# Expert weights loaded from inside the slot loop, slot output and token tables made in TensorE tiles, expert results folded transposed

## What was changed

The first W1, Wg and W2 of expert 0 and W2 of expert 1 have places that are free during the slot loop, and are issued there, W2 of expert 1 in four parts. The later W2 loads are issued by ScalarE on its own queue, in runs of 8 KB in place of 2 KB. In the slot output, the value weights become the stationary operand, so that four heads write four groups of 32 rows of one bank, already turned; the bias and the slot query are added ahead of it. The experts' results are folded as columns and added on the chip to `o2T`, the turned slot output, and no longer pass through memory. In token attention the two blocks become one; keys stay dense, with the four heads of a chunk in four row groups of 32 that write to four banks; values are spread to 64 columns, with two halves of a bank written by two products; the scores of sequence 0 come between WK and VW, and the loads of sequence 1 wait for VW.

```diff
+                nc.tensor.matmul(G[2][:, :], ones[0:1, :], bias["o"][:, :], start=True, stop=False)
+                nc.tensor.matmul(G[2][:, :], every[:, :], sq[:, :], start=False, stop=True).then_inc(pe_step, 1)
...
+                dve.wait_ge(pe_step, KT + 5)
+                nc.vector.tensor_copy(o1[:, :], G[2][:, :])
...
-                with sp.Fori(0, B - 1) as b:
+                for b in range(B - 1):
                     sp.wait_ge(y_ready, b + 1)
                     sp.dma_start(xin[:, :, :], of(x_v, b + 1)).then_inc(x_in, 16)
+                    if b == 0:
+                        sp.dma_start(b2[:, :], I["L0_ffn_e_b2"]).then_inc(gains_in, 16)
+                        for n in range(B):
+                            sp.dma_start(e_gain[n * NS:(n + 1) * NS, :], I["L0_ffn_e_ln_g"]).then_inc(gains_in, 16)
+                            sp.dma_start(e_shift[n * NS:(n + 1) * NS, :], I["L0_ffn_e_ln_b"]).then_inc(gains_in, 16)
                     keep(b)
+                    if 1 <= b <= 4:
+                        load_w2_part(sp, second_w2, I["L0_ffn_e_W2"][1], b - 1, w2_in[1])
                 keep(B - 1)
                 sp.wait_ge(yn_lo_done, B)
                 sp.wait_ge(scored, B * 2)
-                load_w1(sp, first_w1, I["L0_ffn_e_W1"][0], first_w1_in)
+                load_w1(sp, first_w1, I["L0_ffn_e_W1"][0], w1_in[0])
+                sp.wait_ge(g_ready, B * PER + U_Z + 2)
+                load_w1(sp, first_wg, I["L0_ffn_e_Wg"][0], wg_in[0])
                 sp.wait_ge(yT_out, B * 32)
+                sp.wait_ge(g_ready, (B + 1) * PER)
+                load_w2(sp, first_w2, I["L0_ffn_e_W2"][0], w2_in[0])
...
+        pe2, dve2, act2 = (mem.sem(f"d2_{n}") for n in ("pe", "dve", "act"))
+        with nc.Block() as block:
+            @block.tensor
+            def _(pe):
+                for c in range(KT):
                     for k in range(KT):
-                        last = nc.tensor.transpose(G[1][:, k * P:(k + 1) * P], o_att[:, k * P:(k + 1) * P], ident[:, :])
...
-    sp.dma_start(w1[:, :, :].rearrange("p k n -> p (k n)"), src.rearrange("(p k) n -> p (k n)", k=KT)).then_inc(arrival, 16)
+                        for g in range(4):
+                            h = c * 4 + g
+                            last = nc.tensor.matmul(G[0][g * SD:(g + 1) * SD, c * P:(c + 1) * P], wv[:, k, h * SD:(h + 1) * SD],
+                                                    zT[:, k, h, :, :].rearrange("p b s -> p (b s)"), start=k == 0, stop=k == KT - 1)
+                last.then_inc(pe2, 1)
+                pe.wait_ge(dve2, 1)
+                for k in range(KT):
+                    last = nc.tensor.matmul(G[2][:, :], oT[:, k, :], wo[:, k, :], start=k == 0, stop=k == KT - 1)
+                last.then_inc(pe2, 1)
+                pe.wait_ge(dve2, 2)
+                pe.wait_ge(gains_in, (2 * B + 1) * 16)
+                for k in range(KT):
+                    nc.tensor.matmul(G[1][:, k * P:(k + 1) * P], o1[:, k * P:(k + 1) * P], ident[:, :], start=True, stop=False)
+                    last = nc.tensor.matmul(G[1][:, k * P:(k + 1) * P], b2[:, k * P:(k + 1) * P], every[:, :], start=False, stop=True)
...
+                pe.wait_ge(dve2, 4)
+                for k in range(KT):
+                    last = nc.tensor.transpose(G[3][:, k * P:(k + 1) * P], h_in[:, :].rearrange("r (p k) -> r k p", k=KT)[:, k, :], ident[:, :])
+                last.then_inc(pe2, 1)
...
+                act.wait_ge(dve2, 3)
+                nc.scalar.activation(sd[:, :], sd[:, :], ACT.Sqrt).then_inc(act2, 1)
+                act.wait_ge(pe2, 3)
+                nc.scalar.copy(o2T[:, :, :].rearrange("p k n -> p (k n)"), G[1][:, :])
+
...
+                dve.wait_ge(pe2, 1)
+                nc.vector.tensor_tensor(oT[:, :, :], G[0][:, :].rearrange("p (k n) -> p k n", k=KT),
+                                        bv_col[:, :].unsqueeze(2).to_broadcast([P, KT, P]), ALU.add).then_inc(dve2, 1)
+                dve.wait_ge(pe2, 2)
+                nc.vector.tensor_tensor(o1[:, :], G[2][:, :], o1[:, :], ALU.add).then_inc(dve2, 1)
+                nc.vector.drain()
+                nc.vector.bn_stats(stat1[:, :], o1[:, :])
+                nc.vector.drain()
+                nc.vector.bn_aggr(mv[:, :], stat1[:, :])
+                nc.vector.drain()
+                nc.vector.tensor_scalar(sd[:, :], mv[:, 1:2], EPS, None, ALU.add).then_inc(dve2, 1)
+                dve.wait_ge(gains_in, (2 * B + 1) * 16)
+                nc.vector.scalar_tensor_tensor(h_in[:, :], o1[:, :], mv[:, 0:1], e_gain[:, :], ALU.subtract, ALU.mult)
+                dve.wait_ge(act2, 1)
+                nc.vector.reciprocal(sd[:, :], sd[:, :])
+                nc.vector.drain()
+                nc.vector.scalar_tensor_tensor(h_in[:, :], h_in[:, :], sd[:, 0:1], e_shift[:, :], ALU.mult, ALU.add).then_inc(dve2, 1)
+                dve.wait_ge(pe2, 4)
+                for k in range(KT):
+                    nc.vector.tensor_copy(hT[:, k, :, :], G[3][:, k * P:(k + 1) * P].rearrange("p (b e) -> p e b", e=E))
...
+def load_w2(queue, w2, src, arrival):
+
+    queue.dma_start(w2[:, :, :].rearrange("p (q j) n -> p q (j n)", q=4),
+                    src.rearrange("(q p j) n -> p q (j n)", q=4, p=P)).then_inc(arrival, 16)
+
+
+def load_w2_part(queue, w2, src, q, arrival):
+
+    J = FF // 4 // P
+    queue.dma_start(w2[:, q * J:(q + 1) * J, :].rearrange("p j n -> p (j n)"),
+                    src[q * J * P:(q + 1) * J * P, :].rearrange("(p j) n -> p (j n)", p=P)).then_inc(arrival, 16)
...
+                sp.wait_ge(bias_turned, 2)
+                load_w1(sp, wg[1], I["L0_ffn_e_Wg"][1], wg_in[1])
                 with sp.Fori(1, E // 2) as turn:
                     for i in range(2):
-                        load(sp, turn * 2 + i, i, turn)
-                        store(turn * 2 + (i - 2))
-                store(E - 2)
+                        e = turn * 2 + i
+                        sp.wait_ge(u_ready, turn * 2 + (i - 1))
+                        load_w1(sp, w1[i], of(I["L0_ffn_e_W1"], e), w1_in[i])
+                        sp.wait_ge(g_ready, turn * 2 + (i - 1))
+                        load_w1(sp, wg[i], of(I["L0_ffn_e_Wg"], e), wg_in[i])
                 sp.wait_ge(g_ready, E - 1)
                 for i, n in enumerate("qkvo"):
                     sp.dma_start(lent[:, i, :, :] if n != "o" else c_wo[:, :, :],
                                  I[f"L0_ffn_c_W{n}"].rearrange("(k p) n -> p k n", p=P)).then_inc(wq_in if n == "q" else c_weights_in, 16)
-                for b in range(B):
-                    sp.dma_start(lent[b * NS:(b + 1) * NS, 3, 3, :], I["L0_ffn_e_b2"]).then_inc(b2_in, 16)
...
-                            last = nc.tensor.transpose(TB[n][:, j * P:(j + 1) * P], rows[n][:, j * P:(j + 1) * P], ident[:, :])
+                            last = nc.tensor.transpose(TB[n][:, j * P:(j + 1) * P], rows[n][:, j:C:J], ident[:, :])
...
-                    pe.wait_ge(w2_in[i], arrived(e, i))
+                    pe.wait_ge(w2_in[i], arrived(e, i) + 48 * i)
...
                     pe.wait_ge(y_done, e)
-                    nc.tensor.matmul(YS[0:B, :], fold[:, :], y_parts[:, :], start=True, stop=True).then_inc(folded, 1)
+                    for k in range(KT):
+                        last = nc.tensor.matmul(YS[:, k * B:(k + 1) * B], y_parts[:, k * P:(k + 1) * P], fold[:, :], start=True, stop=True)
...
                 def finish(e, i):
                     act.wait_ge(down_ready, e + 1)
-                    act.wait_ge(y_out, e * 16)
+                    act.wait_ge(folded, e)
                     nc.scalar.copy(y_parts[:, :], YB[:, :]).then_inc(parts_taken, 1)
 
...
                     start(e + 1, 1 - i)
                     finish(e, i)
+                    if not isinstance(e, int):
+                        load_w2(act, w2[i], of(I["L0_ffn_e_W2"], e + 2), w2_in[i])
...
                 def finish(e, i):
                     dve.wait_ge(folded, e + 1)
-                    nc.vector.tensor_copy(ys, YS[0:B, :]).then_inc(y_done, 1)
+                    slots = o2T[:, :, :].rearrange("p k (b e) -> p (k b) e", e=E)
+                    to = slots[:, :, e:e + 1] if isinstance(e, int) else slots[:, :, bass.ds(e, 1)]
+                    nc.vector.tensor_tensor(to, to, YS[:, 0:KT * B].unsqueeze(2), ALU.add).then_inc(y_done, 1)
...
+
+        spare = [*TB, *OB]
+        U_WQ, U_K, U_V, U_BK = 0, KT, KT + 1, KT + 2
+        U_WK = U_BK + CH
+        U_VW = U_WK + KT * CH
+        U_END = U_VW + B * HT
+        every_bank = [*spare, *SC]
+        bank_at = [(u - U_BK) % 8 if U_BK <= u < U_VW else u % len(spare) for u in range(U_END)]
+        of_bank = lambda u: every_bank[bank_at[u]]
...
 
+                for n in "kqv":
+                    sp.dma_start(bias[n][:, :], I[f"L0_ffn_c_b{n}"].rearrange("(k p) -> p k", p=P), allow_slow_non_contiguous=True).then_inc(c_small_in, 16)
```

(195 more changed lines are left out.)

169 lines of the change are left out of this document (27 added, 142 removed).

## The program it belongs to

```python
q = jnp.broadcast_to(slot_query, (Bx, NS, D))
o = q + _mha(q, x, x, d_Wq, d_bq, d_Wk, d_bk, d_Wv, d_bv, d_Wo, d_bo)        # slots read the tokens
os = o.reshape(Bx, E, S, D)                                                  # one slot of each sequence per expert
h = _layernorm(os, e_ln_g[None, :, None, :], e_ln_b[None, :, None, :])
u = jax.nn.silu(jnp.einsum('besd,edf->besf', h, e_W1) + e_b1[None, :, None, :])
g = jax.nn.silu(jnp.einsum('besd,edf->besf', h, e_Wg) + e_bg[None, :, None, :])
y = jnp.einsum('besf,efd->besd', u * g, e_W2) + e_b2[None, :, None, :]
o = o + y.reshape(Bx, NS, D)
out = _mha(x, o, o, c_Wq, c_bq, c_Wk, c_bk, c_Wv, c_bv, c_Wo, c_bo)          # tokens read the slots
...
x = x + jnp.tanh(g_ffn[0]) * _L0_ffn_ref(_layernorm(x, axis=-1), ...)
```

## Baseline

| | before |
|---|---|
| time, median of 3 runs | 2633.45 us (2632.62 to 2637.53) |
| the profiled execution's own time | 2635.73 us |
| its span in the trace | 2633.7 us |
| TensorE busy / weight loads | 2307.1 us (88%) / 1691.2 us (64%) |
| VectorE / ScalarE / GpSimd busy | 977.8 / 630.3 / 389.9 us |
| mean granted TensorE clock | 0.928 |
| bytes moved | 467.23 MB, 177 GB/s over the span |

### Its profile

The page is one execution under the profiler, slowest core; times in us unless marked ns, Lnnn a source line. Parts: engine busy times, 40 slices in busy tenths (PEclk is TensorE's granted clock), DMA queues, the critical chain, the costliest instruction groups (busy, mean ns, idle before and its releaser), DMA issues. The chain is left out here.

```text
span 2633.7 us, 29521 instructions
## 1 busy us (share of the span) xinstructions
PE 2307.1 (88%) x11361; PEld 1691.2 (64%) x11361; DVE 977.8 (37%) x1581; ACT 630.3 (24%) x973; POOL 389.9 (15%) x239
## 2 busy tenths in 40 slices
PE   6999999998799999999999999978885555555897
PEld 5677777776688888888888888857651111111476
DVE  7666656654222222222222233335510000001577
ACT  2554444554211111111111111123300000000221
POOL 5443334423000000000000000002200000000022
PEclk9999999999899999999999999989967777777898
DMA  4122221111433333333333533235459999999165
GB/s 156 57 85 85 86 85 54 46 57 58 173 140 139 139 140 140 139 139 140 140 139 139 192 128 127 96 120 191 175 227 414 413 413 420 417 418 350 56 255 207
DMA packets 134340, 467.23 MB, mean 177 GB/s; under 512 B 10531, under 2 KB 12099, under 8 KB 115798
## 3 DMA queue, kind: packets, MB, share of 16 engines
q1 hardware_dynamic: 132390, 465.92, 46.5%
q10 hardware_dynamic: 1872, 0.27, 0.1%
HBM read 382.01 MB, written 84.15 MB: 177 GB/s over the span
## 5 line engine op out<-in xcount | busy, mean ns | idle before, releaser
L1215 DVE TENSOR_TENSOR u<-ff_sig,ff_a 128x512 f32<-128x512 f32 x128 | 88.0, 688 | 452.0 <-ACT ff_sig L1177 452.0
L1177 ACT ACTIVATE ff_sig<-ff_gate 128x512 f32<-128x512 f32 x128 | 76.5, 598 | 744.4 <-PE ff_a L1137 744.4
L1137 PE MATMUL ff_gate<-ff_nT_hi,w_hi 128*128 128x512 f32 x512 | 200.0, 391 | 15.3 <-DMA ff_nT_lo<-xnT 15.3
L1137 PE MATMUL ff_gate<-ff_nT_lo,w_hi 128*128 128x512 f32 x512 | 199.9, 390 | 0.0
L1137 PE MATMUL ff_gate<-ff_nT_hi,w_lo 128*128 128x512 f32 x512 | 199.8, 390 | 0.0
L1137 PE MATMUL ff_a<-ff_nT_hi,w_lo 128*128 128x512 f32 x512 | 199.2, 389 | 0.0
L1137 PE MATMUL ff_a<-ff_nT_lo,w_hi 128*128 128x512 f32 x512 | 199.2, 389 | 0.0
L1151 PE MATMUL ff_down<-w_hi,u_hi 128*128 128x512 f32 x512 | 199.2, 389 | 0.0
L1151 PE MATMUL ff_down<-w_lo,u_hi 128*128 128x512 f32 x512 | 199.2, 389 | 0.0
L1151 PE MATMUL ff_down<-w_hi,u_lo 128*128 128x512 f32 x512 | 199.2, 389 | 0.0
L1137 PE MATMUL ff_a<-ff_nT_hi,w_hi 128*128 128x512 f32 x512 | 199.2, 389 | 0.0
(11 more groups left out here) (353 smaller groups left out, 4563.0 us busy)
## 6 DMA issues: line engine op xcount, KB each, us to landing
e_w<-in_L_ffn_e_W SPq DMA_DIRECT2D x32, 4096.0 KB, 23.5
e_wg<-in_L_ffn_e_Wg SPq DMA_DIRECT2D x16, 4096.0 KB, 28.0
ff_nT_hi<-xnT SPq DMA_DIRECT2D x32, 1024.0 KB, 4.8
ff_nT_lo<-xnT SPq DMA_DIRECT2D x32, 1024.0 KB, 6.8
ff_x<-x SPq DMA_DIRECT2D x32, 1024.0 KB, 8.0
x<-ff_x SPq DMA_DIRECT2D x32, 1024.0 KB, 4.4
ff_raw<-in_L_xattn_Wff SPq DMA_DIRECT2D x36, 256.0 KB, 5.7
xnT<-nT_hi SPq DMA_DIRECT2D x8, 1024.0 KB, 5.1
```

Source lines behind the costliest of these rows:

```text
L1137: last = nc.tensor.matmul(UP[f % 2][g][:, :], w, m_, start=c == 0, stop=c == 3 * KT - 1)
L1177: nc.scalar.activation(sig[:, f % 2, :], UP[f % 2][1][:, :], ACT.Silu).then_inc(sig_ready, 1)
L1215: nc.vector.tensor_tensor(u32[:, f % 2, :], sig[:, f % 2, :], UP[f % 2][0][:, :], ALU.mult).then_inc(u_ready, 1)
```

## On the chip

Change in run time: -2.7%.

The changed kernel takes 2562.84 us (median of four runs, 2560.12 to 2564.61) against 2633.66 us for the kernel before (four runs here): 70.8 us less, a ratio of 0.9728, 95% interval 0.9711 to 0.9744. The prediction was 2572 us in a range of 2546 to 2598.

The account below looks back on a forecast made before the run. The prediction took the expert stage to be bound by transfers, DMA engines full at 414 GB/s. Its terms, 38 + 2 + 10 + 12 + 2 - 3 = 61 us saved, gave 2572 us, range 2546 to 2598.

Parts of the forecast that it names:

- The slot output is in series, and its products shrink to about 7 us: Slot output ahead of the expert stream: products holding VectorE 29.85 us before, turned slot output estimated at 7 us.
- 28 us to the slot output: Slot output: turned products plus 5 us saved behind them let the expert stream start about 28 us earlier.
- 3 us for additions before it: Before and in the slot loop: some 3 us are lost to additions.
- What is loaded in the slot loop comes off the end of the stream: 10 us for W2 of expert 1: Expert stream: W2 of expert 1, 4.2 MB, is already in, worth 10 us at 414 GB/s.
- The stream runs on at 414 GB/s: Expert stage: bound by transfers, DMA engines full at 414 GB/s, the rate used for W2's 10 us.
- From the last fold to the key products about 10 us remain, as the token weights still land: After the experts: without the trip through memory, about 10 of 20.5 us remain; 10 saved.
- The experts end sooner by the 10 us of W2 and the 2 of the store: End of experts: 10 us from W2 of expert 1 already loaded, 2 from a result not waiting for its store.
- VW halves in two column groups, VectorE's low parts pace it, the load of sequence 1 gives back time: 12 saved, and 2 among the keys: Token attention: VW's 27.63 us halves, first scores and a block boundary go; 12 us saved, 2 among keys.
- The load of sequence 1 was charged with 10 us: Token attention: sequence 1's load, no longer behind the first scores, gives some 10 us back.
- ScalarE held at its issues would make it slower: Expert stage: ScalarE waits for queue room at W2 issues, stream runs dry; 84 us cost, 2656 us; slower chance 0.04.
- The 6 us that the prediction put on one: Expert stage, slower case: 6 us in each of 14 experts if ScalarE is held issuing W2 loads.
- the sum of 61 us: Whole kernel: 38 + 2 + 10 + 12 + 2 - 3 = 61 us saved, giving 2572 us.

## Afterwards

### Why the prediction was right, and where its sum was off

The main cause of the 70.8 us is the slot output: it stands in series ahead of a stream of expert weights that is bound by bytes, and became 32.4 us shorter (49.0 to 16.6 us). It is the largest part and not the whole: between the two traces, 72.4 us apart, the token tables gave 16.6 us, the stretch ahead of them 16.4 and the experts 13.4. With the slot output's value products by rows again, and nothing else altered, the kernel took 2583.6 us where the change is at about 2558 on that chip, and the slot output took 41.9 us in the trace: about 25 of the 32.4 us are these products, turned by the swap of operands in four column groups. The other 7 (additions made ahead, a shorter chain behind the products) no run takes apart.

- *The slot output is in series, and its products shrink to about 7 us.* Right. They took 5.33 us. The prediction gave 28 us to the slot output and charged 3 us for additions before it. The traces show 32.4 and 3.5, and other runs of the same loop make the latter 1.0 to 3.5. The Trainium skill, "TensorEngine Tiling (Array Packing)", section "Performance Considerations", has the same step for 32 moving columns: swap the stationary and the moving side and tile the columns fourfold. From 27.49 to 5.33 us here is more than four, but the row form ran at a granted clock of 0.50 and the change at 0.68; scaled by these, as an estimate, it is a factor of 3.8.
- *What is loaded in the slot loop comes off the end of the stream: 10 us for W2 of expert 1.* Right: with that load put back into the expert block the kernel took about 11 us more, and the stage of the experts 10.9.
- *The stream runs on at 414 GB/s.* This step failed: the sum used the old rate for the whole stream, although the change alters the length of W2's runs. With runs of 8 KB it moved 427 to 430 GB/s; with W2 back in runs of 2 KB, 414 to 416, and the kernel took 18 us more. No term of the sum stood for that. It is the runs and not the second queue: with W2 on SyncE's queue in runs of 8 KB the rate was 427 as well. The Trainium skill, "DMA: Bandwidth & Descriptors", section "Rules for kernel authors", says that spreading transfers over issuing engines does not raise bandwidth; this trace agrees.
- *From the last fold to the key products about 10 us remain, as the token weights still land.* The mechanism, no trip through memory, was right, the term mis-sized: 4.1 us remain and 16.4 were saved. The weights had been late because SyncE's queue stood in the stores of the results until 2421 us. Without stores they leave 37 us before the last fold, and the key products wait for no transfer. No run puts the stores or the trip back alone, so how the 16.4 us divide between them is not shown.
- *The experts end sooner by the 10 us of W2 and the 2 of the store.* The stage became 13.4 us shorter, but that this is near 12 is luck, for two things were left out that work against each other. One is the rate, above. The other is the token weights, 4.2 MB: before, they left only 4 us before the last fold, and now they cross inside the stage, in the place of W2 of expert 1. So the stage moves as many bytes as before, 407 GB/s over 467.3 us or 190.2 MB against 418 over 453.9 or 189.7 MB, and its 13.4 us are the rate; what the early W2 makes room for shows in the next stretch, which no longer waits for these weights. The order costs something too: they pass ahead of the last W2, which waits on another queue. With W2 on SyncE's queue, and so ahead of them, the stage was 6.7 us shorter in the trace, and the kernel took 2553.57 us where the change is at about 2558, a difference inside the intervals. At the head of the stream Wg of expert 1 now waits for the place of the bias rows (322 GB/s in the first 16 us); with the bias rows turned first the stage was 3.0 us shorter, hardly more than it differs between runs.
- *VW halves in two column groups, VectorE's low parts pace it, the load of sequence 1 gives back time: 12 saved, and 2 among the keys.* Right in kind: 16.6 us saved. The VW products span 15.4 us in place of 27.63, with one wait of 1.19 us for VectorE's low parts. With VW in full columns the kernel took about 12 us more. The load of sequence 1 was charged with 10 us; its scores wait 4.80 us for it in the trace.
- *ScalarE held at its issues would make it slower.* It did not happen: each of its 14 issues takes 0.38 to 0.41 us. The 6 us that the prediction put on one stand in no row, but the fear had a ground: SyncE was held so before, as told below. ScalarE's queue cost something else, the order in which the last transfers go.

So the range held through a cause rightly named. Against the sum of 61 us the slot output gave 4 us more, the stretch ahead of the key products 6 and the token tables 3; the experts came near by luck, with 18 us for the rate missing from the sum and the bytes of the token weights and the waits at the stage's two ends not counted.

### What to carry to other kernels

Where a stage is bound by bytes, whatever delays its first transfer is paid in full: shorten the work in series ahead of it, start what has a place, and look at the run length of each load before an old rate is used in a sum. A transfer that another stage needs should not stand in a queue behind a store that waits for results; and when loads are spread over two queues, see which of them lands last, for the order in one queue is lost.

### What was not expected of the hardware

With every DMA engine busy, a third of the bytes in runs of 2 KB cost 3% of the rate: 414 to 416 GB/s with W2 alone put back to these runs, against 427 to 430 in the change.

In the kernel before, 14 of the 16 stores of an expert's result, 16 KB each, held SyncE's queue at their issue for 16.8 to 18.7 us, though the result was ready. The DMA engines were busy (share 0.96 during the first); why it takes that long no run shows. The first of them, behind its result:

```profile
1994.47 0.67 DVE L1905 COPY e_y_parts<-e_folded 8x512 f32<-8x512 f32 x1
1995.32 18.03 SPq L1774 DMA_DIRECT2D slot_y<-e_y_parts  x1
```

In the changed kernel with the slot output's products by rows again, TensorE's granted clock was 0.50, its lower level of 1.2 GHz, all through the slot output's products, though the engine was busy 27.00 of 27 us. Just before it had been 0.97, with the engine busy 4.94 of 7 us at the end of the slot loop. In the kernel before, of the same form, it was 0.50 as well; in the change it was 0.68 over the products. Some of the row form's 27.49 us is therefore clock and not form: about 7 us, an estimate, if its time goes with the clock from 0.50 to 0.68. The windows of the kernel with the row form show both stretches (PEclk is the third figure from the right):

```profile
1906.00:1913.00 7.00, 4.94 (x27) 3.80 (x25) 2.79 (x4) 0.46 (x1) 0.00 (x0) 0.97 0.45 145
1913.00:1940.00 27.00, 27.00 (x127) 26.92 (x127) 0.00 (x0) 0.82 (x1) 0.00 (x0) 0.50 0.65 274
```
